# An audio tower on one core: gates of the last expert layer spread over partitions by DMA instead of by matrix products, and the second expert layer gated straight out of PSUM

## The chip, the cores and the metric

The kernel runs on one core of one Trainium2 chip. The metric is the time of one execution on the device, in microseconds; the median of several runs is compared. TensorE (PE), VectorE (DVE), ScalarE (ACT), GpSimd (POOL) and SyncE (SP) each follow a list of instructions of their own and meet at semaphores.

## The reference, cut to what matters

The input, x of 64 x 375 x 16, becomes 45 tokens of 64 features for each of 64 batch entries. Then come a softmax attention, a mixture with one of 32 experts per token, a second attention with phases, and, last, the part that the change touches: a shared three-layer network plus four experts of three layers, of which each token uses the two with the largest gate.

```python
# per expert e:
h = jax.nn.relu(jnp.einsum('baf,efh->ebah', x, eW1) + eb1)    # 64 -> 128
h = jax.nn.relu(jnp.einsum('ebah,ehg->ebag', h, eW2) + eb2)   # 128 -> 64
o = jnp.einsum('ebag,ego->ebao', h, eW3) + eb3                # 64 -> 64
y = shared_mlp(x) + sum over experts of gate_e * o_e          # + residual
```

The gate of a token and an expert is one number. It multiplies 64 features of h (the output of the second layer) and, beside them, the bias eb3. Features lie on partitions in this kernel and tokens along the free dimension, so a gate has to stand on 64 partitions before it can multiply.

## The kernel before, in words

The batch is cut into two halves (one on partitions 0 to 63, one on 64 to 127) and four chunks, numbered 0 to 3; a chunk is a tile of 128 partitions x 360 tokens (8 batch entries of 45). Every stage is a small function of the chunk number, defined once per engine, and the order of the calls on each engine is written out by hand in long lists. The table `psum_plan` gives every tile its PSUM bank and its place in that bank's sequence; `claim` waits until the tile that used the bank last is drained, `arrived` waits for a tile to be filled, `evacuated` for a tile to be drained. The list of every engine is followed strictly in order: an instruction that waits holds back all behind it.

The weights come in one packed array in three DMAs on SP's queue, the tokens in four more. After that SP has nothing to do until the four stores of `out` at the end.

The last stage goes like this. `gate_logits` (PE) for two chunks makes a group of gates; a chain of small DVE instructions (`gate_bias` to `gates_lo`, 128 x 48 or smaller) picks the two largest and leaves the gates, as a high and a low part, in `gp`. `gate_rows` (PE, L639) turns them into rows, so that the gates of a chunk stand on a few partitions with the tokens along them; `gates_out` (DVE, L1692) copies them to `gT`. `gate_spread(c, i)` (PE, L674) multiplies `gT` by a matrix of ones and zeros, `gsel`, which puts two gates on 64 partitions each, for the four tiles i of a chunk. Meanwhile `expert_first` (PE, L652 and L655, evacuated by `expert_out` on L1063 or L1700) and `expert_second` (PE, L666) make the second layer, which `second_out` (ACT, L1070) brings to SBUF as relu(h + eb2) in the tile `e2`. `gated` (DVE, L1708) multiplies the spread gates in PSUM by `e2`, and `expert_third` (PE, L692) sums the products in the bank of `("fin", c)`, together with `shared_third` (L682 for the gated bias `b3s`, L685 for the shared network). `finish` (DVE, L1713) adds the residual, and SP stores the chunk.

Elsewhere two places are named below. `bn_average` (PE, L450) starts a normalisation over all tokens: a chain between DVE and ACT (L1448, L983, L985, L1455, L990) has to end before `centre_late` (PE, L459) can go on, and `centre_early` (L455) and `router_bias` (L466) lie in between. `router_logits` is L475.

Of the kernel before, what the change touches and what calls it, by code (L numbers as in the profile page):

```python
# [8 lines left out]
PATCH, STRIDE, D = 16, 8, 64  # L9
TOK = (SEQ - PATCH) // STRIDE + 1  # L10
BLOCKS = TOK + PATCH // STRIDE - 1
P = 128
# [7 lines left out]
TT = 60  # L20
# [30 lines left out]
    ("eW3", 2 * D), ("eB3", P), ("gsel", HALVES * 2 * P),  # L51
# [14 lines left out]
def psum_plan():  # L66

    held = [  # L70
        ["setup", ("tok", 0), "fold1", ("var1", 1), ("var1", 3), ("pv", 0), ("cen2", 0), ("var2", 2), ("oh", 0), ("hid",
        0, 6), ("hid", 1, 3), ("hid", 2, 4), ("oh", 3), ("hid", 3, 4), ("k1", 0), ("k2", 0), ("hid", 3, 3), ("ret", 1),
# [12 lines left out]
        ("lg", 3), ("hid", 1, 5), ("hid", 0, 7), ("hid", 2, 6), ("hid", 3, 1), ("v3", 1), ("hid", 3, 2), ("st", 0),  # L85
# [6 lines left out]
        [("tok", 3), ("cen1", 3), ("q", 3), ("v", 1), ("pv+", 1), ("cen2", 2), ("hid", 0, 5), ("hid", 1, 0), ("hid", 1,  # L92
# [11 lines left out]
    ]  # L104
    plan = {}
    for b, tiles in enumerate(held):
        released = 0
        for use, tile in enumerate(tiles):
            plan[tile] = (b, use, released, tiles[use - 1] if use else None)
            released += not tile[0].endswith("+")  # L110
    return plan


def audio_tower_kernel(nc, xblk, wpack, out):
    plan = psum_plan()
    each = range(CHUNKS)
    with ExitStack() as ctx:
# [53 lines left out]
        b3s = sb("b3s", P, dt=F32R)  # L171
        router_bs = sb("router_bs", HALVES * NE, dt=F32R)
# [3 lines left out]
        e2 = sb("e2", 2, 4, CW)  # L176
# [9 lines left out]
        gp = sb("gp", CHUNKS, NT, P, dt=F32R)  # L186

        hl, x3, xk = q, x2, e2[:, 0]
# [33 lines left out]
        ONE_HOT_SPLIT, FIRST_SPLIT, IDENT_SPLIT, GSEL_SPLIT, SPLITS, EW1_SPLIT = 3, 11, 12, 13, 15, 17  # L222
        xh_ready = sem("xh_ready")
        x4h_ready, x4l_ready = ([sem(f"{n}{c}") for c in each] for n in ("x4h_ready", "x4l_ready"))
        xl_ready = [sem(f"xl_ready{c}") for c in each]
# [63 lines left out]
        def _(sp):  # L289
# [8 lines left out]
            for c in each:  # L298
                evacuated(sp, ("fin", c))
                sp.dma_start(out[:, c], res[:, c, :]).then_inc(out_stored, 16)  # L300
            sp.wait_ge(out_stored, 16 * CHUNKS)

        @block.tensor
        def _(pe):
# [327 lines left out]
            def gate_rows(c):  # L632

                pe.wait_ge(weights_split, IDENT_SPLIT)
                pe.wait_ge(gp_ready[c // 2], 1)
                t = ("gt", c)
                claim(pe, t)
                for u in range(NT):
                    last = mm(bank[plan[t][0]][:, 2 * u * TT:2 * (u + 1) * TT], gp[:, c, u, :],  # L639
                              ident_r[:, :].rearrange("p (s t) -> p s t", s=2)[:, :, 0:TT], start=True, stop=True)  # L640
                last.then_inc(full(t), 1)

# [44 lines left out]
            def expert_third(c, i):  # L687
# [3 lines left out]
                evacuated(pe, ("g", c, i))  # L691
# [26 lines left out]
            variance(0, 3)  # L718
            centre(1, h0, 1)
            fold_values()  # L720
            variance(1, 0)
            centre(1, h0, 2)
            variance(1, 1)
            fold_query()
            centre(1, h0, 3)
            variance(1, 2)
            query(0)
            variance(1, 3)
            query(1)
            scores(0)  # L730
            query(2)
            scores(1)
            scores(2)
            query(3)
            values(0)
            scores(3)
            values(1)
            values(2)
            turn(0)
            values(3)  # L740
            turn(1)
            weigh(0)
# [6 lines left out]
            router_bias(0)  # L749
            bn_average()  # L750
            centre_early(1)
            router_bias(1)
            centre_early(2)
            centre_early(3)
# [3 lines left out]
            centre_late(2)  # L758
# [1301 lines left out]
```

## Time and profile before

| | |
|---|---|
| median of 3 runs | 138.85 us (138.07 to 140.56) |
| the profiled execution's own time | 138.76 us |
| its span (first to last instruction) | 137.0 us |
| PE busy | 131.7 us, 96% |
| DVE busy | 93.1 us, 68% |
| ACT busy | 84.6 us, 62% |
| POOL busy | 30.5 us, 22% |
| granted TensorE clock | 1.00 |

The span is what the trace covers; 1.76 us of the execution's time lie around it. Busy shares are means over stages with different limits. The ends of matrix products are modelled, so a busy PE is not a PE that starts products as fast as it can.

### The profile page before, as it was taken

To read this page: it belongs to the slowest core of one execution; us is meant where nothing else is said; L and a number is where in the kernel's file an instruction comes from. 1 tells how busy PE (TensorE), PEld (TensorE's weight loads), DVE (VectorE), ACT (ScalarE), POOL (GpSimd) and SP (SyncE) were. 2 spreads that over 40 slices of the span, in tenths; PEclk is the share of its full clock that TensorE was granted. 3 is DMA by queue.
4 is the path that set the end of the run, shared out by engine and by line. 5 is a ranking of instruction groups with operands and counts; after the bars stand their busy time and mean duration, and the time that the engine had idled before them with its cause. 6 is when DMAs were issued, how large, how long until landed. Compare 5 with 4: busy or idle time off the path is not lost.

```text
span 137.0 us, 3825 instructions
## 1 busy us (share of the span) xinstructions
PE 131.7 (96%) x1510; PEld 81.1 (59%) x1510; DVE 93.1 (68%) x236; ACT 84.6 (62%) x174; POOL 30.5 (22%) x45
## 2 busy tenths in 40 slices
PE   6899999999999999999999999999999999999991
PEld 6844665897545867445465733657665677445650
DVE  0004779999656959765758444799966789957853
ACT  3038896645479763425898428999978996352400
POOL 5000049899902300870000001300000310000000
PEclk9999999999999999999999999999999999999999
DMA  4998000000000000000000000000000000000303
GB/s 90 411 467 366 0 5 0 5 0 0 7 2 0 5 0 0 0 5 0 0 5 0 5 0 0 7 0 5 5 2 0 5 0 0 5 0 0 110 0 108
DMA packets 1602, 5.55 MB, mean 40 GB/s; under 512 B 177, under 2 KB 817, under 8 KB 1457
## 3 DMA queue, kind: packets, MB, share of 16 engines
q1 hardware_dynamic: 1440, 4.93, 9.3%
q10 hardware_dynamic: 144, 0.38, 0.8%
q8 instruction: 12, 0.20, 0.6%
q14 instruction: 6, 0.04, 0.1%
HBM read 4.57 MB, written 0.74 MB: 39 GB/s over the span
## 4 chain that ended last, share of the span: by engine, by line
PE 86%; DVE 8%; ACT 2%; issue 1%; DVEq 0%
PE psum L520 8%; PE psum L373 8%; PE psum L666 8%; PE psum L652 5%; PE psum L500 5%; PE psum L330 4%; PE psum L692 3%; PE psum L532 3%; PE psum L704 3%; PE psum L510 2%; PE psum L674 2%; DVE e L1430 2%; PE psum L685 2%; PE psum L348 2%; PE psum L548 2%; PE psum L503 2%
## 5 line engine op out<-in xcount | busy, mean ns | idle before, releaser
L1297 POOL TENSOR_TENSOR xl<-x,xh 128x360 fp32r<-128x360 f32 x4 | 3.5, 887 | 45.9 <-DVE xh L1495 45.6
L373 PE MATMUL psum<-sq,W 128*128 128x360 f32 x32 | 12.7, 490 | 0.3 <-ACT sq L939 0.3
L945 ACT ACTIVATE rstd<-psum,eps 128x360 f32<-128x360 f32 x20 | 11.2, 558 | 2.8 <-PE psum L373 1.6
L666 PE MATMUL psum<-hid,W 128*64 128x360 f32 x64 | 12.6, 475 | 0.0
L520 PE MATMUL psum<-hid,W 128*64 128x360 f32 x64 | 12.3, 485 | 0.0
L1518 DVE TENSOR_SCALAR hid<-psum 128x360 f32<-128x360 f32 x17 | 8.5, 526 | 4.9 <-PE psum L510 4.9
L939 ACT ACTIVATE sq<-psum 128x360 f32<-128x360 f32 x16 | 7.4, 464 | 6.5 <-PE psum L348 4.8
L1070 ACT ACTIVATE e<-psum,W 128x360 f32<-128x360 f32 x16 | 8.4, 559 | 4.5 <-PE psum L666 4.3
L1013 ACT ACTIVATE hid<-psum 128x360 f32<-128x360 f32 x15 | 6.5, 471 | 7.1 <-PE psum L510 7.1
L1700 DVE TENSOR_SCALAR hid<-psum,W 128x360 f32<-128x360 f32 x19 | 10.3, 583 | 0.6 <-PE psum L655 0.6
L1388 DVE TENSOR_TENSOR x<-psum,rstd 128x360 f32<-128x360 f32 x16 | 8.3, 529 | 3.5 <-ACT rstd L949 3.3
L949 ACT ACTIVATE rstd<-rstd 128x360 f32<-128x360 f32 x20 | 9.9, 503 | 0.4
L1708 DVE TENSOR_TENSOR ge<-psum,e 128x360 f32<-128x360 f32 x16 | 7.7, 526 | 2.4 <-PE psum L674 2.3
L652 PE MATMUL psum<-xh,e1s 64*128 64x360 f32 x64 | 8.7, 349 | 0.0
L500 PE MATMUL psum<-xh,w1s 64*128 64x360 f32 x64 | 8.6, 345 | 0.0
L1284 POOL TENSOR_SCALAR e<-x 128x360 f32<-128x360 f32 x4 | 4.5, 1113 | 16.9 <-DVE x L1388 16.6
L373 PEld LDWEIGHTS psum<-sq,W 128*128 128x128 f32 x32 | 5.3, 188 | 4.4 <-issue 1.9
L666 PEld LDWEIGHTS psum<-hid,W 128*64 128x64 f32 x64 | 4.6, 136 | 4.6 <-issue 3.0
L1291 POOL TENSOR_TENSOR xl<-x,xh 128x360 fp32r<-128x360 f32 x4 | 3.7, 935 | 14.7 <-ACT xh L1000 7.6
L1378 DVE SCALAR_TENSOR_TENSOR z<-psum,tokW_centred,rstd 128x360 f32<-128x360 f32 x4 | 2.4, 592 | 6.7 <-ACT rstd L949 6.6
L1063 ACT ACTIVATE hid<-psum,W 128x360 f32<-128x360 f32 x13 | 6.7, 565 | 0.3 <-PE psum L655 0.2
L500 PEld LDWEIGHTS psum<-xh,w1s 64*128 64x128 f32 x64 | 5.3, 184 | 2.4 <-issue 1.6
(206 smaller groups left out, 305.0 us busy)
## 6 DMA issues: line engine op xcount, KB each, us to landing
W<-wpack SPq DMA_DIRECT2D x1, 2410.0 KB, 11.0
X<-xblk SPq DMA_DIRECT2D x3, 368.0 KB, 5.6
out<-X SPq DMA_DIRECT2D x4, 180.0 KB, 1.9
W<-wpack SPq DMA_DIRECT2D x1, 451.0 KB, 5.1
X<-xblk ACTq DMA_DIRECT2D x1, 368.0 KB, 4.0
W<-wpack SPq DMA_DIRECT2D x1, 129.5 KB, 3.7
```

Of the source, the lines that this page charges most:

```text
L373: mm(ps(t), w("mean"), sq[:, c, :], start=True, stop=True).then_inc(full(t), 1)
L500: mm(ps(pair[h]), w1s[half[h], i, m, :], xh[half[h], c, :], start=(i == 0), stop=False)
L520: last = mm(ps(t, half[h]), w("W2", m * D, D), hid[:, c % 2, h * MT + m, :], start=False, stop=(m == MT - 1))
L652: mm(ps(pair[h]), e1s[half[h], i, x * P:(x + 1) * P], x4h[half[h], c, :], start=(i == 0), stop=False)
L666: last = mm(ps(t, half[j]), w("eW2", x * D, D), hid[:, c % 2, h * EX + x, :], start=True, stop=True)
L945: f(rstd[:, c, :], ps(t), ACT.Ln, bias=eps[:, 0:1]).then_inc(free(t), 1)
L949: f(rstd[:, c, :], rstd[:, c, :], ACT.Exp, scale=-0.5).then_inc(rstd_ready[i], 1)
L1070: f(e2[:, c % 2, i, :], ps(t), ACT.Relu, bias=w("eb2", i % 2, 1)).then_inc(free(t), 1)
L1388: tt(by_batch(dst[:, c, 0:CW]) if i > 1 else xa[:, c, :, 0:TOK], by_batch(ps(t)), by_batch(rstd[:, c, :]), ALU.mult).then_inc(free(t), 1)
L1518: ts(hid[:, c % 2, i, :], ps(t), 0.0, None, ALU.max).then_inc(free(t), 1)
L1700: ts(hid[:, c % 2, h * EX + x, :], ps(t), w("eb1", x, 1), 0.0, ALU.add, ALU.max).then_inc(free(t), 1)
L1708: tt(ge[:, c % 2, i, :], ps(t), e2[:, c % 2, i, :], ALU.mult).then_inc(free(t), 1)
```

## The change

What it does:

- `gate_rows` leaves every gate in two forms of rows. Rows 0 to 31 of the tile are for `gT` as before (a rounded part and its remainder), and rows 32 to 39 hold the eight whole gates of a chunk, as the sum of two products: `gp` and a new `gp2` that has the remainder. Each chunk takes 6 products instead of 3.
- `gate_rows_out` (ACT in all four chunks) copies rows 32 to 39 (8 x 360) to SBUF, in the tensor `q`, and signals `rows_ready`.
- SP, in `spread_gates(c, i)`, issues two DMAs for each tile i: each reads one row of 360 gates, 1,440 bytes, and writes it to 64 partitions of `gsp`. That is 8 DMAs per chunk and 32 in all, and `gate_spread` with its 16 products is gone.
- `second_out` is gone. `gated` reads the second layer in PSUM and computes max(h, -eb2) * gate, which is (relu(h + eb2) - eb2) * gate. The missing eb2 * gate is put back by the gated bias: eb3 becomes eb3 + eb2 @ eW3, which `third_bias` (PE), `third_bias_out` (DVE) and `split_third_bias` (POOL) compute once, near the normalisation.
- `gated` now waits for the product, for `spread[c][i]` (both DMAs) and, in chunks 2 and 3, for the bank of two chunks before; `spread_gates` of chunks 2 and 3 waits until the `gated` that read the same place of `gsp` is done.
- The bank table and the order of the calls on every engine are written anew, and some copies change their engine.

The core of the diff:

```diff
+        b3f = sb("b3f", P)
+        least2 = sb("least2", 2)
-        e2 = sb("e2", 2, 4, CW)
+        gsp = sb("gsp", 2, 4, CW)
+        SENT = 4
+        gp2 = sb("gp2", SENT, NT, P, dt=F32R)
...
+            def spread_gates(c, i):
+                sp.wait_ge(rows_ready[c], 1)
+                if c >= 2:
+                    evacuated(sp, ("e2", c - 2, i))
+                for j in range(2):
+                    row = 32 + 2 * i + j
+                    sp.dma_start(gsp[half[j], c % 2, i, :],
+                                 q[row:row + 1, c, 0:CW].rearrange("p (o n) -> p o n", o=1).broadcast_to([1, D, CW]))\
+                        .then_inc(spread[c][i], 16)
...
+            def third_bias():
+
+                pe.wait_ge(w_loaded[2], 16)
+                claim(pe, "b3p")
+                b = bank[plan["b3p"][0]]
+                for h in range(HALVES):
+                    for pair in range(2):
+                        for r in (0, D):
+                            last = mm(b[r:r + 2 * HALVES * EX, D * (1 - h):D * (2 - h)],
+                                      w("eb2s", (pair * 2 + h) * 2 * HALVES * EX, 2 * HALVES * EX),
+                                      w("eW3", pair * D, D), start=(pair == 0), stop=(pair == 1))
+                last.then_inc(full("b3p"), 1)
...
-                pe.wait_ge(gp_ready[c // 2], 1)
+                pe.wait_ge(gp_ready[c // 2], 2 if c < SENT else 1)
...
+                    last = mm(at, gp[:, c, u, :], columns, start=True, stop=(c >= SENT))
+                    if c < SENT:
+                        last = mm(at, gp2[:, c, u, :], columns, start=False, stop=True)
...
+            def gate_rows_out(c):
+                t = ("gt", c)
+                arrived(act, t)
+                f(q[32:40, c, 0:CW], ps(t, slice(32, 40)), ACT.Copy).then_inc(rows_ready[c], 1)
...
+            def third_bias_out():
+                arrived(dve, "b3p")
+                b = bank[plan["b3p"][0]]
+                ts(least2[:, :], w("eb2"), -1.0, None, ALU.mult)
+                for r in (0, D):
+                    rows = slice(r, r + 2 * HALVES * EX)
+                    last = tt(b3f[rows, :], b[rows, 0:P], w("eB3", rows=rows), ALU.add)
+                last.then_inc(free("b3p"), 1)
...
             def gated(c, i):
-                t = ("g", c, i)
+                t = ("e2", c, i)
                 arrived(dve, t)
-                evacuated(dve, ("e2", c, i))
+                dve.wait_ge(spread[c][i], 32)
                 if c >= 2:
                     arrived(dve, ("fin", c - 2))
-                tt(ge[:, c % 2, i, :], ps(t), e2[:, c % 2, i, :], ALU.mult).then_inc(free(t), 1)
+                stt(out=ge[:, c % 2, i, :], in0=ps(t), scalar=least2[:, i % 2:i % 2 + 1], in1=gsp[:, c % 2, i, :],
+                    op0=ALU.max, op1=ALU.mult).then_inc(free(t), 1)
...
-            gate_spread(3, 0)
-            gate_spread(2, 0)
...
+            spread_gates(0, 0)
+            spread_gates(0, 2)
```

SP's list before: the loads (L291 to L296) and then the stores (L300).

```order
L291 DMA W<-wpack 128x259
L292 DMA X<-xblk 128x736
L293 DMA W<-wpack 128x902
L295 DMA X<-xblk 128x736 x2
L296 DMA W<-wpack 128x4820
L300 DMA out<-X 128x360 x4
```

And now: 32 DMAs of a row of gates (L306) stand between the loads and the stores (L312).

```order
L293 DMA W<-wpack 128x259
L294 DMA X<-xblk 128x736
L295 DMA W<-wpack 128x902
L297 DMA X<-xblk 128x736 x2
L298 DMA W<-wpack 128x4884
L306 DMA gsp<-q 64x1x360 x32
L312 DMA out<-X 128x360 x4
```

A store, and each row DMA of chunks 2 and 3, is thus behind all row DMAs of the chunks before it.

PE's list before, from behind the rows of the second group of gates (L639, `gate_rows` of chunks 2 and 3) to the end. L674 is `gate_spread`, L666 `expert_second`, L692 `expert_third`, L682 and L685 `shared_third`.

```order
L674 MATMUL psum<-route,gsel 128x360
L666 MATMUL psum<-hid,W 64x360 x2
L692 MATMUL psum<-ge,W 64x360 x2
L666 MATMUL psum<-hid,W 64x360 x4
L692 MATMUL psum<-ge,W 64x360
L666 MATMUL psum<-hid,W 64x360 x2
L674 MATMUL psum<-route,gsel 128x360 x8
L682 MATMUL psum<-route,b3s 128x360
L685 MATMUL psum<-h,W 64x360 x2
L682 MATMUL psum<-route,b3s 128x360
L685 MATMUL psum<-h,W 64x360 x2
L692 MATMUL psum<-ge,W 64x360 x8
```

Now, the last rows of the list (L731 with L734 is `shared_third`, L715 `expert_second`, L741 `expert_third`). Between `gate_rows` of chunk 3 and the first of them now stand, besides three tiles of the second and third layer, five calls of `expert_first` and one of `shared_second`.

```order
L662 MATMUL psum<-z,W 128x360 x2
L731 MATMUL psum<-route,b3s 128x360
L734 MATMUL psum<-h,W 64x360 x2
L715 MATMUL psum<-hid,W 64x360 x2
L741 MATMUL psum<-ge,W 64x360
L715 MATMUL psum<-hid,W 64x360 x4
L741 MATMUL psum<-ge,W 64x360 x2
L731 MATMUL psum<-route,b3s 128x360
L734 MATMUL psum<-h,W 64x360 x2
L715 MATMUL psum<-hid,W 64x360 x8
L741 MATMUL psum<-ge,W 64x360 x7
```

The eight spreads of chunks 2 and 3 (L674 x8) are gone from the place ahead of `shared_third`; and where `expert_second` was over before `shared_third` of chunk 2, the last four tiles of it of chunks 2 and 3 (L715 x8) now come right before the last seven products of the third layer, which wait for row DMAs through `gated`.

DVE's list at the start of the second group's chain of gates before (L1561 `gate_bias`, L1568 to L1596 the next small steps, L1700 `expert_out`, L1553 `s2_out`, L1708 `gated`):

```order
L1561 TENSOR_TENSOR gl<-psum,W 128x48
L1568 TENSOR_REDUCE gs<-gl 128x12
L1572 TENSOR_TENSOR gl<-gl,gs 128x48
L1708 TENSOR_TENSOR ge<-psum,e 128x360
L1700 TENSOR_SCALAR hid<-psum,W 128x360 x3
L1576 TENSOR_REDUCE gs<-ga 128x12
L1700 TENSOR_SCALAR hid<-psum,W 128x360 x2
L1580 RECIPROCAL gs<-gs 128x12
L1700 TENSOR_SCALAR hid<-psum,W 128x360
L1584 TENSOR_TENSOR ga<-ga,gs 128x48
L1553 TENSOR_SCALAR h<-psum,W 128x360
L1588 TENSOR_REDUCE gs<-ga 128x12
```

And the same place now (L1610 is `gate_bias`, L1789 the new `gated`, the rest small steps):

```order
L1611 TENSOR_TENSOR gl<-psum,W 128x48
L1618 TENSOR_REDUCE gs<-gl 128x12
L1789 SCALAR_TENSOR_TENSOR ge<-psum,least,gsp 128x360
L1622 TENSOR_TENSOR gl<-gl,gs 128x48
L1789 SCALAR_TENSOR_TENSOR ge<-psum,least,gsp 128x360
L1626 TENSOR_REDUCE gs<-ga 128x12
L1630 RECIPROCAL gs<-gs 128x12
L1634 TENSOR_TENSOR ga<-ga,gs 128x48
L1789 SCALAR_TENSOR_TENSOR ge<-psum,least,gsp 128x360
L1638 TENSOR_REDUCE gs<-ga 128x12
L1642 TENSOR_TENSOR gc<-ga,gs 128x48
L1646 TENSOR_TENSOR gc<-gc,W 128x48
```

The evacuations of the first layer that stood inside the chain before `gates_lo` have gone to other places or to ACT; four `gated`, each with a wait for a DMA, stand there now.

## Rows read from the trace of the kernel before

**Rows 1.** The page: busy time, share of the span and instructions

```profile
PE 131.7 (96%) x1510; PEld 81.1 (59%) x1510; DVE 93.1 (68%) x236; ACT 84.6 (62%) x174; POOL 30.5 (22%) x45
```

**Rows 2.** The page: chain that ended last, shares by engine

```profile
PE 86%; DVE 8%; ACT 2%; issue 1%; DVEq 0%
```

**Rows 3.** The same chain in order of time: start, length in us, engine, line

```profile
101.35 0.61 PE psum L629 x4
101.96 0.75 PE psum L348 x4
102.71 1.36 PE psum L666 x8
...
104.84 0.81 PE psum L639 x6
...
106.33 0.55 PE psum L674 x3
...
111.45 0.33 PE psum L652 x4
...
115.30 0.69 PE psum L674 x3
...
117.91 0.76 PE psum L685 x4
118.66 0.60 PE psum L666 x4
...
123.09 0.36 PE psum L674
123.45 0.61 PE psum L639 x6
124.06 0.22 PE psum L674
...
128.06 1.52 PE psum L674 x8
...
131.62 1.88 PE psum L692 x12
```

**Rows 4.** The same chain at the normalisation, 38 to 40 us

```profile
38.03 0.54 ACT q L977
38.57 0.58 ACT q L990
39.19 0.87 PE psum L459 x2
```

**Rows 5.** Groups by line: busy us, mean ns of one, idle before

```profile
L1070 ACT ACTIVATE e<-psum,W 128x360 f32<-128x360 f32 x16 | 8.4, 559 | 4.5 <-PE psum L666 4.3
L1708 DVE TENSOR_TENSOR ge<-psum,e 128x360 f32<-128x360 f32 x16 | 7.7, 526 | 2.4 <-PE psum L674 2.3
L1713 DVE SCALAR_TENSOR_TENSOR X<-psum,W,X 128x360 f32<-128x360 f32 x4 | 2.4, 593 | 2.1 <-PE psum L692 2.1
L475 PE MATMUL psum<-W,x 128*64 128x64 f32 x48 | 2.3, 230 | 0.0
```

**Rows 6.** DVE in order of time: ends of the two chains of gates

```profile
103.91 0.26 DVE L1687 TENSOR_TENSOR gp<-gsum,gp 128x96 fp32r<-128x96 f32 x1
...
109.54 0.21 DVE L1561 TENSOR_TENSOR gl<-psum,W 128x48 f32<-128x48 f32 x1 [0.55 <-PE psum L612]
...
121.80 0.26 DVE L1687 TENSOR_TENSOR gp<-gsum,gp 128x96 fp32r<-128x96 f32 x1
```

**Rows 7.** SP in order of time: start and length of its issues

```profile
0.74 0.38 SPq L291 DMA_DIRECT2D W<-wpack  x1
...
3.33 0.50 SPq L296 DMA_DIRECT2D W<-wpack  x1
```

**Rows 8.** The page: bandwidth by slice, and DMA issues with KB and us to landing

```profile
GB/s 90 411 467 366 0 5 0 5 0 0 7 2 0 5 0 0 0 5 0 0 5 0 5 0 0 7 0 5 5 2 0 5 0 0 5 0 0 110 0 108
...
out<-X SPq DMA_DIRECT2D x4, 180.0 KB, 1.9
```

More of the change, by code:

```diff
@@ L854, in _ @@
-            scores_pair(1)
+            expert_first(1, 1)
             expert_first(1, 2)
             shared_second(0)
+            expert_second(0, 0)
+            expert_first(0, 2)
+            expert_second(1, 0)
+            scores_pair(1)
+            expert_first(0, 3)
+            expert_first(1, 3)
             retrieve_pair(1)
-            expert_first(1, 3)
+            gate_rows(0)
+            centre(4, h3, 2)
             shared_second(1)
-            centre(4, h3, 2)
-            expert_second(1, 2)
@@ L862, in _ @@
-            expert_second(0, 1)
-            variance_and_centre(4, 2, h3, 3)
-            gate_rows(0)
-            gate_rows(1)
-            variance(4, 3)
-            gate_spread(0, 0)
-            gate_spread(0, 2)
-            gate_spread(1, 0)
-            expert_second(1, 1)
-            expert_second(1, 3)
-            gate_logits(2)
-            expert_second(0, 3)
-            gate_logits(3)
-            shared_first(1)
+            variance_and_centre(4, 2, h3, 3)
+            expert_second(0, 2)
@@ L876, in _ @@
+            variance(4, 3)
+            gate_rows(1)
+            shared_third(0)
+            gate_logits(2)
+            expert_second(0, 1)
+            gate_logits(3)
+            expert_second(0, 3)
+            shared_first(1)
+            expert_third(0, 0)
+            expert_second(1, 2)
+            expert_third(0, 2)
             expert_first(2, 0)
+            shared_second(2)
             expert_first(2, 1)
             expert_first(2, 2)
+            shared_third(1)
+            expert_third(0, 1)
@@ L879, in _ @@
+            expert_second(1, 1)
+            expert_third(0, 3)
+            expert_second(2, 0)
+            gate_rows(2)
+            gate_rows(3)
+            expert_third(1, 0)
+            expert_third(1, 2)
+            expert_second(1, 3)
+            expert_first(2, 3)
             expert_first(3, 0)
             expert_first(3, 1)
-            expert_first(2, 3)
-            shared_second(2)
             expert_first(3, 2)
             expert_first(3, 3)
-            gate_spread(1, 2)
@@ L898, in _ @@
[L898 to L903 removed]
+            expert_second(3, 2)
+            expert_third(2, 0)
+            expert_third(1, 3)
+            shared_third(3)
             expert_second(2, 1)
[L905 to L906 removed]
+            expert_second(2, 3)
             expert_second(3, 1)
[L908 to L909 removed]
@@ L925, in _ @@
-            expert_third(3, 2)
             expert_third(2, 3)
@@ L1678, in gates_hi @@
             def gates_hi(g):
                 dve.wait_ge(gate_step[g], 14)
-                dve.wait_ge(gp_clear, 1)
-                gates, hi, _ = gate_parts(g)
-                nc.vector.tensor_copy(hi, gates).then_inc(gate_step[g], 1)
+                dve.wait_ge(gp_clear, 2)
+                step = 4 if 2 * g < SENT else 8
+                gates, parts = gate_parts(g, 16 // step)
+                nc.vector.tensor_copy(parts[:, :, 0:16:step, :], gates).then_inc(gate_step[g], 1)
             def gates_lo(g):
@@ L1685, in gates_lo @@
                 dve.wait_ge(gate_step[g], 15)
-                gates, hi, lo = gate_parts(g)
-                tt(lo, gates, hi, ALU.subtract).then_inc(gp_ready[g], 1)
+                gates, parts = gate_parts(g, 2)
+                tt(parts[:, :, 1:16:8, :], gates, parts[:, :, 0:16:8, :], ALU.subtract).then_inc(gp_ready[g], 1)
+                if 2 * g < SENT:
+                    gates, parts = gate_parts(g, 1)
+                    sums = gp2[:, :, :, :].rearrange("p c u (s g) -> p (c u) s g", g=HALVES * EX)
+                    tiles = slice(g * GT // 4, (g + 1) * GT // 4)
+                    tt(sums[:, tiles, 4:5, :], gates, parts[:, :, 0:1, :], ALU.subtract).then_inc(gp_ready[g], 1)
@@ L1914, in _ @@
             gated(1, 2)
-            gated(1, 1)
-            expert_out(2, 3, 0)
-            gated(0, 1)
             top_rank(1)
@@ L1936, in _ @@
             gates_lo(1)
-            gated(0, 3)
-            gated(1, 3)
-            gates_out(3)
-            finish(0)
+            gated(1, 1)
+            expert_space(2)
+            expert_out(2, 2, 1)
+            finish(0)
+            gates_out(2)
+            gates_out(3)
+            gated(1, 3)
+            expert_out(2, 3, 1)
+            expert_space(3)
+            expert_out(3, 0, 1)
+            expert_out(3, 1, 0)
+            expert_out(3, 2, 0)
+            gated(2, 0)
+            expert_out(3, 3, 0)
             s2_out(3, 0)
-            gates_out(2)
-            finish(1)
+            expert_out(3, 2, 1)
+            s2_out(3, 1)
+            gated(2, 2)
+            expert_out(3, 3, 1)
             gated(3, 0)
             gated(3, 2)
-            gated(2, 0)
-            gated(2, 2)
             gated(2, 1)
+            gated(2, 3)
+            finish(1)
             gated(3, 1)
             gated(3, 3)
-            gated(2, 3)
             finish(2)
@@ L2041, in pack_weights @@
         put("eb2", a["L1_ffn_eb2"][x][:, None], D * (x % 2), x // 2)
+        for h in range(HALVES):
+            for r in range(2):
+                put("eb2s", a["L1_ffn_eb2"][x][:, None], D * (x % 2), (((x // 2) * 2 + h) * 2 + r) * HALVES * EX + h * EX + x)
     return pack
```

541 lines of the change are left out of this document (272 added, 269 removed), and 53 rows, old and new, of the table held.

## The prediction

> **What bounds the kernel now.** I read the page's busy times first: PE 96% of the span, DVE 68%, ACT 62% [rows 1]. Since ends of products are modelled, the next view is the chain that ended last: 86% of it is PE and 8% DVE [rows 2]. The same chain in order of time shows where the change acts: from 101 us to 133.5 us it is PE piece after piece, with the 16 spreads (L674) among them [rows 3]. The exception nearby is the normalisation just before 39 us, where DVE and ACT carry the chain [rows 4]. So a product that leaves PE after 85 us is worth its whole length, work that leaves ACT or DVE is worth nothing by itself, and a new wait on PE costs its whole length.
>
> The profiled execution took 138.76 us with a span of 137.0, 0.1 us under the median of 138.85; the sum is made against 138.76.
>
> **The change part by part.**
>
> *Spreads removed.* The five pieces of L674 on the chain are 0.55 + 0.69 + 0.36 + 0.22 + 1.52 = 3.34 us for 16 products [rows 3]. All lie in PE's unbroken stretch: -3.3 us.
>
> *More products in `gate_rows`.* 6 products took 0.81 us once and 0.61 us once [rows 3], so 0.10 us each where nothing changes ahead of them. 12 more: +1.2 us, on PE's path.
>
> *`third_bias`.* Eight fp32 products of 64 columns. The nearest row is L475 with the same columns, 48 records in 2.3 us [rows 5], and two records make one product, so 8 are 0.8 us. They stand behind `bn_average`, where PE has filling work until the normalisation lets `centre_late` go: ACT's second ReLU (0.58 us from 38.57) ends just before the second L459 at 39.19 [rows 4]. The fill may now end some tenths later than the first ReLU. Against that, `weighed_out(3)`, which stood between the two ReLUs (0.54 us at 38.03), now runs ahead of L983, while ACT waits for the chain. Its removal gives up to -0.5; the bias costs 0, or +0.8 if its cover is gone. I take -0.2 for both, since the fill only lacks some 0.3 us.
>
> *`second_out` removed.* 8.4 us of ACT [rows 5], in exchange for four copies of 8 x 360; at most 0.56 each like L1070 itself. ACT (62% busy [rows 1]) is hardly on the chain, 2% [rows 2], so 0. What it buys is that tiles of the second layer need no copy before `gated`; their banks are now held until the gates have come, and PE's order has been spread accordingly.
>
> *`gated`.* The form with two operations takes 0.59 us against 0.53 (L1713 against L1708 [rows 5]): 16 x 0.06 = +1.0 us of DVE, which waits about that long for spreads now. 0.
>
> *The first group of gates.* `gate_rows(0)` began at 104.84. L629 (0.61), L348 (0.75) and the L666 of 1.36 us, that stood ahead of it [rows 3], are behind it now, as are a centring and variance pair of the size of L348's, and one more tile of the second layer too (0.60): together 0.61 + 0.75 + 1.36 + 0.75 + 0.60 = 4.1 us, so PE arrives at 100.8. DVE left the gates at 104.17 [rows 6]; four large operations ahead of that have gone elsewhere (two `expert_out`, two `add_h3`, about 0.5 each by L1713 and L1708 less their overlap) and one small one (0.26) came: 102.4, or 101.3 if the waits in between go too. PE waits 0.5 to 1.6 us; I take 0.8, because part of those waits was for ACT, which has less to do. The wait is in front of everything, so +0.8.
>
> *The second group.* Its chain ran from 109.54 to 122.06, 12.5 us [rows 6], with 14 large operations of DVE between the small ones. Now there are four, all `gated`, and one small step more: 12.5 - 10 x 0.5 + 0.26 = 7.8 us. The chain starts when the second `gate_logits` is done, at 109.5 before. Ahead of that are now three spreads (0.55) and four tiles of the second layer (0.60 each) fewer, and more of these: the row products (0.6), one `shared_third` (0.76 for L685 and 0.36 for L682, by a spread of the same shape) and the wait of 0.8 [rows 3]: 109.5 - 0.55 - 2.4 + 0.6 + 1.1 + 0.8 = 109.1. So the gates are ready at 116.9. PE has until `gate_rows(2)` four tiles of the second layer (2.4), four products of the third (0.30 each by L692, 1.2), three `expert_first` (0.5 each: 0.33 for L652, half of it for L655), one `shared_first` (0.76), one `shared_second` (0.6), one `shared_third` (1.1) and some four changes of shape at 0.15, the excess of a first piece over a later one: 8.2 us, so 117.3. Nothing to add, and hardly a reserve.
>
> *The row DMAs.* One moves 64 x 1,440 = 92,160 bytes. No row of this trace shows a DMA that reads one partition for all its packets, nor one that both reads and writes SBUF. Bounds for the pace of the queue: below, what SP takes to issue, six loads of which the first starts at 0.74 and the sixth at 3.33, so 0.52 each [rows 7]; above, if all packets of a DMA had to come out of one partition at one engine's share of the best slice, 467/16 = 29 GB/s, 3.16 us each [rows 8]. From issue to landing a store of twice the bytes took 1.9 us [rows 8]. I take 0.52 and 1.9, as the store is the nearest row: its packets have the same 1,440 bytes. The rows of chunk 0 are copied by 102.9; its eight DMAs land from 105.3 to 108.4. The first `gated` makes DVE wait a microsecond; behind it queue both `normalise` for the second `gate_logits`, which PE reaches some 2 us later, so 0. Chunk 1 starts at about 107.6, when ACT comes to its copy; its first two pairs land at 110.0 and 111.1, before the second chain asks for them (111.5 and 112.6). For chunks 2 and 3, whose first rows end at 118.0, 16 DMAs start at 118.5 and the last lands at 118.5 + 15 x 0.52 + 1.9 = 128.2. It is needed when the last tile of the second layer ends, seven products of the third layer (2.1 us) before PE's end. That end was 133.9 (L692's last piece, 131.62 + 1.88 for 12 of 16 records [rows 3], and the rest) and comes 1.3 us earlier by these terms: 132.6, less 2.1 is 130.5. Reserve 2.3 us; the pace may rise to 0.67 us. The queue also holds the stores, which come later: 0.
>
> Sum: -3.3 + 1.2 - 0.2 + 0.8 = -1.5, so 138.76 - 1.5 = **137.3 us**. The end (third layer, two `finish`, store) keeps its form. Bounds within this course: L639's share halved, no wait at the first group and half a microsecond from the ReLU give -3.2, 135.6; the full 1.6 us of wait, a bias without cover and a microsecond at `gate_rows(2)` give +1.6, 140.4.
>
> **The rivals.**
>
> *The row DMAs are slower than SP issues them, and become the bound.* Everything turns on the pace t of the SP queue, and DVE's strict order makes it worse: `gated(1, 2)` waits inside the second chain of gates. At t = 0.9, chunk 0 is through at 110.1, the second pair of chunk 1 lands at 115.6 less 0.9 = 114.7, 2.1 us late, the gates follow, PE stands about 1.8 us, and the last row lands at 120.4 + 13.5 + 1.9 = 135.8 instead of 130.5: +5.3, 142.6 us. At 1.0 it is 145.1. Slower by over 2% from t = 0.85. For it: 16 engines read the same few partitions; against it: bulk loads moved 467 GB/s [rows 8], 0.2 us for such a DMA.
>
> *One source partition serves one stream.* At 3.16 us each, 32 DMAs from 102.9 on end at 153.4 if two of them go side by side, at 204 if not; with the last `gated`, third layer, `finish` and store (3.8 us) and 1.8 around the span that is 159 to 210 us. No row speaks for or against it: the loads and stores touch all partitions.
>
> The Trainium skill (SBUF — State Buffer, section on the DMA port swizzle) says that DMA bandwidth goes by how many of 16 ports the partitions reach, about 27 GB/s a port, with four neighbouring partitions (and their like 32 away) on one port. Rows 32 to 35 would share one port and rows 36 to 39 another, 3.4 us a DMA and two at a time, which by that page is this rival's lower case, an estimate of about 162 us. The page's measurements are of transfers whose engines, too, were few, so I don't make it the likeliest.
>
> *The new order is worth more, or less, than the edit.* All lists are rewritten, and a prediction by parts doesn't see waits between 42 and 84 us. PE is never idle there now, so a gain is hardly to be had and a loss can be. Against a large one: the work in this stretch is the same. Worth -1 to +2: 136.3 to 139.3, inside the forecast's bounds; as a loss beyond them, 141 to 143.
>
> **How the numbers follow.** The forecast's course (135.6 to 140.4) gets 0.62; a pace between 0.67 and 1.0 (139 to 145) 0.16; the single source (159 and more) 0.13; a worse order beyond the bounds 0.04; a better one, under 135.6, 0.05. The range from 135.6 to 143.5 leaves out the single source, the better order and a part of the slow pace, 0.2 together. Of the forecast's course 0.12 lies under 136.0, which with the better order makes 0.17 for faster by over 2%; slower by over 2% (above 141.5) are the single source, most of the slow pace and the worse order, 0.30; 0.53 remain. The three runs before spread by 1.8%, so 2% is about what such a measurement tells from no change.
>
> **What would show it.** After: no L674; `gate_rows` at about 1.2 us for a chunk pair; a wait of under 1.6 us on PE at the first `gate_rows`, from the small steps of DVE; SP issues about 0.5 us apart in blocks of eight and sixteen, landing within 2 us; ACT under 80 us busy; DVE's waits before `gated` short except for the first. Wrong it would be if `gated` waited for DMAs again and again, if DMA issues took several microseconds to land, or if PE showed waits before 84 us that it has not now.

## The result, and the profile after

The changed kernel takes **187.43 us** (median of 4 runs, 186.31 to 190.86) against 139.70 for the kernel before in the same comparison: 1.349 times as long, 95% interval 1.343 to 1.355. The forecast was 137.3, the range 135.6 to 143.5. Ratios here leave executions out that were disturbed, which show a longer span for the same program. The profiled execution took 186.31 us with a span of 184.5.

The page of the changed kernel, the lines that answer to [rows 1], [rows 2] and [rows 8]: busy times; the granted clock of PE by slices of 4.6 us (tenths of 2.4 GHz); bandwidth by slice; the chain's shares by engine; then the two groups of DMAs.

```profile
PE 145.6 (79%) x1522; PEld 84.3 (46%) x1522; DVE 93.3 (51%) x237; ACT 81.8 (44%) x166; POOL 32.2 (17%) x48
...
PEclk9999999999999999999999996579559996965585
...
GB/s 165 443 390 0 4 0 4 5 2 0 4 0 4 2 0 4 4 0 4 4 0 5 9 26 45 48 38 42 49 42 24 29 47 42 42 48 53 43 97 81
...
PE 55%; SPq 27%; DMA 10%; DVE 5%; issue 2%; ACT 1%; DVEq 0%
...
gsp<-q SPq DMA_DIRECT2D x32, 90.0 KB, 8.7
out<-X SPq DMA_DIRECT2D x4, 180.0 KB, 3.8
```

PE fell from 96% of the span to 79%, and the chain, 86% PE before, is now 37% SP's issues and DMAs. A row DMA lands 8.7 us after its issue (the median), not 1.9. While they run alone, 24 to 53 GB/s move, about a tenth of what the loads at the start reach; the last two slices have the stores in them. SP in order of time says how long this lasts:

```profile
103.77 69.70 SPq L306 DMA_DIRECT2D gsp<-q  x32
173.51 9.12 SPq L312 DMA_DIRECT2D out<-X  x4
```

32 DMAs in 69.7 us are 2.18 us each, with one pause. The end of the chain in order of time has the pause and the last DMA:

```profile
125.48 8.77 DMA gsp<-q
...
134.34 0.60 DVE ge L1789
...
135.18 0.97 PE psum L701 x4
...
137.05 1.40 PE psum L734 x4
...
140.64 0.25 PE psum L674
...
141.49 0.47 ACT q L1089
141.97 0.46 SPq L306
...
149.64 3.43 SPq L306
...
170.56 8.88 DMA gsp<-q
...
179.53 0.60 DVE ge L1789
...
180.18 1.47 PE psum L741 x2
```

From 103.8 to 179.5 us the end is set by this queue, but for 7.7 us in the middle: sixteen DMAs, of which the last is issued by 136.8, a stop until the rows of chunk 2 exist (141.97), sixteen more, 8.9 us to land, and one `gated`, one pair of third-layer products and `finish` behind it. Who pays can be seen on DVE, in order of time around the second chain of gates (which [rows 6] has at 109.54 to 122.06), with the idle time before an instruction in brackets:

```profile
112.33 0.59 DVE L1789 SCALAR_TENSOR_TENSOR ge<-psum,least,gsp 128x360 f32<-128x360 f32 x1 [6.91 <-DMA gsp<-q]
...
117.36 0.59 DVE L1789 SCALAR_TENSOR_TENSOR ge<-psum,least,gsp 128x360 f32<-128x360 f32 x1 [3.11 <-DMA gsp<-q]
117.86 0.20 DVE L1611 TENSOR_TENSOR gl<-psum,W 128x48 f32<-128x48 f32 x1
...
130.35 0.59 DVE L1789 SCALAR_TENSOR_TENSOR ge<-psum,least,gsp 128x360 f32<-128x360 f32 x1 [3.69 <-DMA gsp<-q]
...
134.34 0.59 DVE L1789 SCALAR_TENSOR_TENSOR ge<-psum,least,gsp 128x360 f32<-128x360 f32 x1 [2.81 <-DMA gsp<-q]
...
138.13 0.20 DVE L1743 TENSOR_TENSOR gp<-gsum,gp 128x48 fp32r<-128x48 f32 x1
```

Each `gated` up to 134 us waits for its DMA, and since DVE works in order, the small steps of the second gates queue behind: that chain takes 20.5 us instead of the 7.8 forecast and ends at 138.3. PE is later still. Its next products of `expert_first` (L701) wait for the `gated` at 134.34, and with what stands behind them it comes to `gate_rows` of chunk 2 (L674) only at 140.6, 2.3 us after the gates. Both lists are held by the same DMAs, and together they make the queue's pause. By group:

```profile
L1789 DVE SCALAR_TENSOR_TENSOR ge<-psum,least,gsp 128x360 f32<-128x360 f32 x16 | 9.3, 592 | 51.2 <-DMA gsp<-q 45.3
L715 PE MATMUL psum<-hid,W 128*64 128x360 f32 x64 | 18.3, 636 | 16.2 <-DVE ge L1789 12.7
```

The second layer's product L715 takes 636 ns where L666 took 475 before: with PE waiting for its banks, the granted clock goes from 1.00 to a mean of 0.59 between 110 and 120 us, that is, most of that stretch at the lower level, 1.2 GHz, and wavers until the end. It adds little to the time, as from 104 us on PE is on the chain in two places only. Behind the `gated` at 134.34 the clock is at the lower level (a mean of 0.50 up to 138 us), and the pieces of L701, L704, L731 and L734 take 0.97, 0.30, 0.60 and 1.40 us where x1 below, with the clock at 1.00, has 0.53, 0.16, 0.36 and 0.76: 1.5 us. Behind the last DMA stand 1.47 us of products at the lower level. By these figures the clock is worth some 2 us of the 48, an estimate.

### The profile page after: what moved, and what is told of

The parts are those of the page before. It is cut to its first block, busy times and chain, and to the rows that moved or that the text cites. A ratio compares the mean times of both kernels' runs of the same rounds, so it can differ in the third digit from the quotient of the medians.

```text
span 184.5 us, 3864 instructions
## 1 busy us (share of the span) xinstructions
PE 145.6 (79%) x1522; PEld 84.3 (46%) x1522; DVE 93.3 (51%) x237; ACT 81.8 (44%) x166; POOL 32.2 (17%) x48
## 3 DMA queue, kind: packets, MB, share of 16 engines
q1 hardware_dynamic: 4000, 7.91, 37.8%
## 4 chain that ended last, share of the span: by engine, by line
PE 55%; SPq 27%; DMA 10%; DVE 5%; issue 2%; ACT 1%; DVEq 0%
SPq L306 26%; DMA gsp<-q 10%; PE psum L553 6%; PE psum L406 6%; PE psum L533 4%; PE psum L363 3%; PE psum L701 3%; PE psum L753 2%; PE psum L565 2%; PE psum L543 2%; PE psum L488 2%; PE psum L581 2%; PE psum L715 1%; DVE e L1480 1%; PE psum L413 1%
## 5 line engine op out<-in xcount | busy, mean ns | idle before, releaser
L1789 DVE SCALAR_TENSOR_TENSOR ge<-psum,least,gsp 128x360 f32<-128x360 f32 x16 | 9.3, 592 | 51.2 <-DMA gsp<-q 45.3
L715 PE MATMUL psum<-hid,W 128*64 128x360 f32 x64 | 18.3, 636 | 16.2 <-DVE ge L1789 12.7
L715 PEld LDWEIGHTS psum<-hid,W 128*64 128x64 f32 x64 | 5.8, 174 | 23.8 <-DVE ge L1789 15.4
L1331 POOL TENSOR_TENSOR xl<-x,xh 128x360 fp32r<-128x360 f32 x4 | 3.5, 886 | 73.9 <-ACT xh L1029 49.2
L741 PE MATMUL psum<-ge,W 128*64 128x360 f32 x32 | 12.7, 689 | 3.2 <-DVE ge L1789 3.2
L553 PE MATMUL psum<-hid,W 128*64 128x360 f32 x64 | 12.2, 483 | 0.0
L979 ACT ACTIVATE rstd<-psum,eps 128x360 f32<-128x360 f32 x20 | 11.2, 558 | 2.2 <-PE psum L406 1.9
L701 PE MATMUL psum<-xh,e1s 64*128 64x360 f32 x64 | 10.2, 397 | 1.8 <-DVE ge L1789 1.6
L662 PE MATMUL psum<-z,W 64*128 64x360 f32 x16 | 4.0, 578 | 6.8 <-DVE ge L1789 6.8
L1105 ACT ACTIVATE hid<-psum,W 128x360 f32<-128x360 f32 x15 | 7.9, 557 | 2.7 <-PE psum L704 2.7
L1568 DVE TENSOR_SCALAR hid<-psum 128x360 f32<-128x360 f32 x15 | 7.4, 526 | 3.4 <-PE psum L543 3.4
L741 PEld LDWEIGHTS psum<-ge,W 128*64 128x64 f32 x32 | 4.7, 199 | 9.3 <-issue 4.9
L701 PEld LDWEIGHTS psum<-xh,e1s 64*128 64x128 f32 x64 | 5.8, 201 | 6.5 <-issue 6.3
```

The source lines that it names most:

```text
L553: last = mm(ps(t, half[h]), w("W2", m * D, D), hid[:, c % 2, h * MT + m, :], start=False, stop=(m == MT - 1))
L701: mm(ps(pair[h]), e1s[half[h], i, x * P:(x + 1) * P], x4h[half[h], c, :], start=(i == 0), stop=False)
L715: last = mm(ps(t, half[j]), w("eW2", x * D, D), hid[:, c % 2, h * EX + x, :], start=True, stop=True)
L741: last = mm(ps(t, half[1 - h]), w("eW3", pair * D, D), ge[:, c % 2, i, :], start=False, stop=(pair == 1))
L979: f(rstd[:, c, :], ps(t), ACT.Ln, bias=eps[:, 0:1]).then_inc(free(t), 1)
L1789: stt(out=ge[:, c % 2, i, :], in0=ps(t), scalar=least2[:, i % 2:i % 2 + 1], in1=gsp[:, c % 2, i, :], op0=ALU.max, op1=ALU.mult).then_inc(f ...
```

## Experiments

Ten kernels. Theory A: a DMA that spreads one SBUF partition is limited by its source. Theory B: by the queue, the number of packets, or SBUF on both sides. Theory C, in the first expectations only: a source that is read again and again is slow to issue.

**m1: row DMAs alone.** Three single DMAs, then nine kinds of eight DMAs of 64 x 1,440 bytes (64 x 360 in stage 9), each stage begun when the last has landed; no arithmetic at all.

```diff
+ stage(3, [one(32 + k) for k in range(8)])        # rows 32 to 39
+ stage(4, [one(4 * k) for k in range(8)])         # rows 0, 4 .. 28
+ stage(5, [one(32)] * 8)
+ stage(6, [one(32 + k % 4) for k in range(8)])    # rows 32 to 35
+ stage(7, [a[half[k % 2], 0:CW] for k in range(8)])
+ stage(8, [hbm(32 + k) for k in range(8)])
+ stage(9, [one(32 + k)[:, :, 0:90] for k in range(8)], 90)
+ stage(10, [one([0, 64, 4, 68, 8, 72, 12, 76][k]) for k in range(8)])
+ stage(11, [one([0, 32, 1, 33, 2, 34, 3, 35][k]) for k in range(8)])
```

> Not the tower: a kernel that only makes DMAs on SP, in twelve stages, each waited for before the next; its output is not the reference's. A DMA has 64 packets of 1,440 bytes. Stages: 0 one DMA from partition 32; 1 one DMA from 64 partitions; 2 one from a row of HBM; then eight DMAs each: 3 from partitions 32 to 39 one each (as in the changed kernel); 4 from partitions 0, 4, 8 to 28; 5 all from partition 32; 6 from 32 to 35; 7 from 64 partitions; 8 from rows of HBM; 9 as 3 with a quarter of the bytes; 10 from 0, 64, 4, 68, 8, 72, 12, 76; 11 from 0, 32, 1, 33, 2, 34, 3, 35. In the changed kernel 32 row DMAs took about 2.2 us each. Theory A, the source: all packets of a DMA read one partition, and near neighbours share its path. Then stage 3 takes 16 to 20 us, 5, 6 and 11 at least as long, up to 28, and 4, 7, 8 and 10 at most 7 us. Theory B, SBUF to SBUF is slow by the packet whatever the source: 3, 4, 5, 6, 7, 10, 11 all take 16 to 20 us, 8 at most 7. Theory C, a source that is repeated is slow to issue: 3, 4, 5, 6, 8, 10, 11 take 16 to 20 us, only 7 at most 7, and 9 as long as 3.

Stages 3 to 11, one line each: start and end, length, (DVE, POOL), clock, busy share of the 16 DMA engines, GB/s.

```profile
17.82:45.20 27.38, 0.00 (x0) 0.00 (x0) 1.00 0.77 27
45.21:59.21 14.00, 0.00 (x0) 0.00 (x0) 1.00 0.67 53
59.23:88.36 29.13, 0.00 (x0) 0.00 (x0) 1.00 0.81 25
88.37:117.52 29.15, 0.00 (x0) 0.00 (x0) 1.00 0.81 25
117.53:124.02 6.49, 0.00 (x0) 0.00 (x0) 1.00 0.48 114
124.04:131.44 7.40, 0.00 (x0) 0.00 (x0) 1.00 0.58 100
131.46:139.19 7.73, 0.00 (x0) 0.00 (x0) 1.00 0.42 24
139.21:153.52 14.31, 0.00 (x0) 0.00 (x0) 1.00 0.68 52
153.54:182.67 29.13, 0.00 (x0) 0.00 (x0) 1.00 0.81 25
```

Stage 3 takes 27.4 us and not the 16 to 20 expected: in this order the rows of one group of four follow each other, as m2 below bears out. From its fourth DMA on SP's issue ends only about when an older DMA lands (the fourth at 23.2 us, where the first lands at 23.4; the fifth at 26.6 and the second at 26.8), so about four are under way. Within stage 3 the issues (shortest, median and longest in ns) show the pace:

```profile
L99 SPq DMA_DIRECT2D b<-a x4: 723/3416/3423, 19.0 to 26.7; - x4
```

That is 92,160 / 3.42 = 27 GB/s. From 64 partitions or from HBM the same bytes in the same packets go at SP's own 0.64 us, so neither the number of packets nor the destination is it, and as the rows of HBM are read 64 times too, Theory C falls. A quarter of the bytes from the same rows lands 0.73 us apart instead of 3.1: the time goes by the bytes out of the partition, at least down to SP's own pace. Four neighbours are like one partition (stage 6), and so are 0 to 3 together with 32 to 35 (stage 11). The Trainium skill (SBUF — State Buffer, section on the DMA port swizzle) says just that, one port of about 27 GB/s for four neighbours and their like 32 away, and the trace agrees. If nothing but the ports counted, eight rows on eight ports would run at the pace of the issues, as expected; measured are 14.0 and 14.3 us for eight, on eight even ports (stage 4) and on even and odd (stage 10). They land 1.3 us apart, so ports apart are worth a factor of 2 to 2.6, not eight. Part of that is the queue: each lands about 5.3 us after its issue, and four under way make 1.3 us each, an estimate that fits.

**x1: no row DMAs.** The changed kernel without the 32 DMAs and the waits for them.

```diff
-                dve.wait_ge(spread[c][i], 32)
-                    sp.dma_start(gsp[half[j], c % 2, i, :], q[row:row + 1, c, 0:CW] ...)
+            dve.memset(gsp[:, 1], 1.0)
```

> The changed kernel without the 32 row DMAs and the waits for them: gated multiplies by what stands in the tile already, so the gates are left out of the products of the third layer; everything else is there. If the row DMAs alone made the kernel slow, this takes 136 to 139 us, as the prediction's sum said for row DMAs that arrive in time. Rival: other parts (the doubled gate rows, the held PSUM banks, the new order) cost too; then it is above 141 us and PE shows waits before the gates.

139.56 us (8 runs) against 138.71: ratio 1.006 (1.003 to 1.008). The DMAs are thus worth 187.4 - 139.6 = 47.9 us, all of the loss. But the rest of the change, at transfers that cost nothing, is no gain either, where -1.5 was forecast. With no DMA in the way the forecast of both groups holds: gates written by 101.5 and 116.9 us, PE at `gate_rows(2)` at 117.64 (forecast 117.3), and `gated` hardly waits:

```profile
L1781 DVE SCALAR_TENSOR_TENSOR ge<-psum,least,gsp 128x360 f32<-128x360 f32 x16 | 9.2, 586 | 2.5 <-PE psum L734 1.3
```

**x2: the same DMAs from 64 partitions.**

```diff
-                    row = 32 + 2 * i + j
-                                 q[row:row + 1, c, 0:CW].rearrange(...).broadcast_to([1, D, CW]))
+                    sp.dma_start(gsp[half[j], c % 2, i, :], q[half[j], c, 0:CW])
```

> The changed kernel with each row DMA replaced by a copy of 64 partitions to 64 partitions of SBUF, same number, bytes and packets; the gates are wrong by it. Theory A (one source partition): the pace falls to what SP issues, 0.4 to 0.6 us, and the kernel takes 136 to 141 us. Theory B (SBUF to SBUF): still about 2.2 us a DMA and 180 to 190 us. Theory C (repeated source): as A.

Three of its four runs are 139.51 to 141.79, ratio 1.015 (1.004 to 1.026). The fourth took 206.66 us at a mean granted clock of 0.565; it has no trace, and its cause is not known. The profiled one, of 141.79, ends its first 32 products at 15.04 us where the kernel before has 13.00, a late load that no edit touches; 139.51 is the better number. Count, bytes, destination, queue and waits are those of the changed kernel, so 46 to 48 us hang on the source alone. Its DMAs and its `gated`:

```profile
L1786 DVE SCALAR_TENSOR_TENSOR ge<-psum,least,gsp 128x360 f32<-128x360 f32 x16 | 9.2, 588 | 3.7 <-DMA gsp<-q 1.4
...
gsp<-q SPq DMA_DIRECT2D x32, 90.0 KB, 2.1
```

**x3: rows four partitions apart.** The eight whole gates are written to partitions 32, 36, ... 60 (full computation).

```diff
-                    row = 32 + 2 * i + j
+                    row = 32 + 4 * (2 * i + j)
-                f(q[32:40, c, 0:CW], ps(t, slice(32, 40)), ...)
+                f(q[32:64, c, 0:CW], ps(t, slice(32, 64)), ...)
```

> The changed kernel with the eight whole gates of a chunk on partitions 32, 36, 40 to 60 instead of 32 to 39 (one small DVE instruction more for each group). Theory A with a path shared by four neighbours: eight paths instead of two, the pace falls to a quarter, about 0.55 us, and the kernel takes 137 to 142 us. Theory A with the single partition or the whole block of 32 as the narrow place, B and C: no change, 183 to 191 us.

161.67 us (159.73 to 164.17). Between the profiled runs, 159.73 and 186.31, it is better by 27 us, so which partitions the rows lie on does matter, and it is still 21 us off x1, where 137 to 142 us in all were expected: 32 DMAs in 45.3 us, 1.4 each with the pause, and 1.3 us apart at landing as in stage 4 of m1.

```profile
L1792 DVE SCALAR_TENSOR_TENSOR ge<-psum,least,gsp 128x360 f32<-128x360 f32 x16 | 9.3, 591 | 25.0 <-DMA gsp<-q 22.8
...
gsp<-q SPq DMA_DIRECT2D x32, 90.0 KB, 5.6
```

**m2: the kernel's order, and two queues, alone.**

```diff
+ for k, row in enumerate([32, 33, 36, 37, 34, 35, 38, 39]): sp.dma_start(b[...], one(row))
+ both = {1: [4 * k for k in range(8)], 2: [32, 33, 32, 33, 34, 35, 34, 35]}   # even k by SP, odd k by ACT
+ sp.dma_start(scratch[:, :], a[32:40, 0:CW])      # to HBM
+ for k in range(8): sp.dma_start(b[half[k % 2], k, 0:CW], hbm(k))
+ for k in range(4): sp.dma_start(b[:, k, 0:CW], pair(2 * k))
```

> DMAs of 64 x 1,440 bytes by themselves, as in the first such kernel, eight to a stage: rows 32, 33, 36, 37, 34, 35, 38, 39 in the changed kernel's own order; rows 0, 4, ... 28 issued half by SP and half by ACT; rows 32 to 35 twice, again half by each; a store of eight rows to HBM and eight broadcasts from there; the same by four DMAs of two rows for 128 partitions; four plain copies of 128 partitions. Theory A (rows of one group of four neighbours are one stream of 3.4 us a DMA, two groups overlap, and a queue holds about four DMAs): 17 us for the first stage (2.2 each, as in the kernel), about 8 us for the second since two queues hold twice as many, 27 us for the third whatever the queues, the store to HBM 2 us, then 0.64 us a DMA and 3 us to land. Theory B (the queue and its 16 engines set the pace, not the source): 27 us for the first, 8 us for the second and about 14 us for the third, since a second queue halves it.

Stages in this order, the last being four plain copies of 128 partitions:

```profile
7.94:29.71 21.77, 0.00 (x0) 0.00 (x0) 1.00 0.73 34
29.73:40.90 11.17, 0.00 (x0) 0.00 (x0) 1.00 0.66 66
40.92:70.20 29.28, 0.00 (x0) 0.00 (x0) 1.00 0.80 25
70.22:71.58 1.36, 0.00 (x0) 0.00 (x0) 1.00 0.04 8
71.60:78.62 7.02, 0.00 (x0) 0.00 (x0) 1.00 0.38 105
78.63:97.02 18.39, 0.00 (x0) 0.00 (x0) 1.00 0.11 40
97.03:101.16 4.13, 0.00 (x0) 0.00 (x0) 1.00 0.50 179
```

The kernel's order alternates between 32 to 35 and 36 to 39. The stage takes 21.8 us, as the 17 expected left out the landing of the first. The eight DMAs land over 16.1 us after the first has, 2.3 us apart, and in the kernel the first sixteen over 33.9 us, 2.3 apart too, so nothing else in the kernel slows them; in plain order (m1, stage 3) the same rows landed 3.1 apart. A second queue does nothing for rows of one group (29.3 us, as Theory A has it). For rows on eight groups it gives 11.2 us instead of 14.0, not the 8 expected: they land 0.9 us apart and not 1.3, so the depth of one queue is a part of why ports apart don't run side by side, and not all of it. The engines are 66% busy there, at 66 GB/s; what holds them is open.

**x4: rows by way of HBM** (full computation).

```diff
+                sp.dma_start(scratch[8 * c:8 * c + 8, :], q[32:40, c, 0:CW]).then_inc(bounced[c], 16)
+                sp.wait_ge(bounced[c], 16)
-                                 q[row:row + 1, c, 0:CW]...
+                                 scratch[row + j:row + j + 1, :]...
```

> The changed kernel with the eight rows of a chunk stored to HBM first and spread from there; 32 spreading DMAs as before, output the same. Theory A (the source partitions in SBUF cost the 48 us): the spreads run at 0.64 us each and land in 3 us; each chunk starts 2 us later for the store. The time falls from 187.4 to about 143 us (141 to 146), the rest above 139.6 being gated waits for the later start of chunks 1 to 3. Theory B (a spread by 64 short packets is slow wherever its source lies): over 155 us.

144.36 us (143.75 to 147.25), ratio 1.041 (1.037 to 1.046). The store costs 1.4 to 1.9 us, then the spreads go at SP's pace:

```profile
L1799 DVE SCALAR_TENSOR_TENSOR ge<-psum,least,gsp 128x360 f32<-128x360 f32 x16 | 9.3, 590 | 9.8 <-DMA gsp<-scratch 8.4
...
gsp<-scratch SPq DMA_DIRECT2D x32, 90.0 KB, 2.7
```

43 of the 48 us come back with the same 32 DMAs from another source. The other 5 are waits of `gated`: a chunk's gates need the store and 2.7 us more.

**x5 and x6: the early order of before.** In x1 (for x5) and x4 (for x6), PE, ACT and DVE get the order of before up to the attention's last weighing, with its banks.

```diff
             scores(0)
-            scores(1)
             query(2)
+            scores(1)
+            scores(2)
+            query(3)
             values(0)
-            query(3)
-            scores(2)
...
```

> The changed kernel without its row DMAs, with the order of before on PE, ACT and DVE from the first tokens to the attention's last weighing (up to about 35 us), and its banks there. It leaves the gates' rows out of the product, as the kernel without row DMAs did. Theory A (the 1.0 us by which the changed kernel reaches the batch normalisation later, 36.46 against 35.41, is the new order in the softmax stretch, where DVE is what the chain runs through): 138.5 us, 1.0 less than the 139.56 of the kernel without row DMAs. Theory B (the delay is made up or taken elsewhere before the gates, so that order early does not matter): 139.5 us.

> Both edits: rows spread from HBM and the early order of before; the full computation. Theory A: 1.0 us under the kernel with the HBM rows alone, about 142 us. Theory B: the same as that kernel.

x5: 139.07 us, ratio 1.004 (1.002 to 1.006) against x1's 1.006; x6: 144.56 against x4's 144.36, no difference. The expected 1.0 us is there where it was made: from the start of the tokens to the end of the weighing x5 takes 27.85 us, x1 28.94, before 27.98. From there to the end of `centre_late` x5 needs 8.73 and x1 7.91: of 1.1 us won, 0.8 are given back at the normalisation, which DVE and ACT carry. 0.3 us remain in the profiles and by the ratios, 0.5 by the medians; the two intervals overlap, so even that is not clear of the noise, and in x6 nothing is seen of it.

**x7 and x8: two terms of the sum, each alone in the kernel before.** x7 drops the 16 spreads (and leaves the gates out of `gated`); x8 issues each product of `gate_rows` twice.

```diff
-            gate_spread(0, 0)        (x7: all 16)
+                    for k in range(2):        (x8: around the product in gate_rows)
```

> The kernel before, in its own order, without its 16 spreading products (they and their tiles are left out; gated multiplies the second layer's output with itself, so it leaves the gates out). If the first term of the sum is right as a property of PE's path, -3.3 us: about 135.4 against 138.7. If the spreads were also cover for gated and for the second layer's evacuation, which end later than they, less: -1.5 to -2.5, that is 136.2 to 137.2.

> The kernel before with each product of gate_rows issued twice into the same tile (12 more products; the gates come doubled). If 0.10 us each is right: +1.2, about 139.9. If they cost less, as the trace of the changed kernel has it (0.8 us for six in its first chunk, as before for the first six): +0.6 to +0.9, about 139.4.

x7: 136.69 us, ratio 0.986 (0.984 to 0.988), -2.0 us. x8: 140.76, ratio 1.016 (1.011 to 1.021), +2.0 by the medians; its four shorter spans, 138.0 to 138.5 against 136.6 to 137.1, say +1.3, and so does its chain, where the two pieces of `gate_rows` grew from 1.42 to 2.76 us. Pieces of x7's chain show where the rest of its 3.3 us stayed:

```profile
106.17 0.82 PE psum L633 x4
107.00 0.83 PE psum L633 x4
...
115.10 0.41 PE psum L649
...
129.23 2.22 PE psum L659 x13
```

L633 (0.82 + 0.83) is the L666 that stood in one piece of 1.36 behind the first spreads, and the third layer's last piece is 2.22 where 1.88 stood [rows 3], with a record more. Summed over the chain from 100 us on, the third layer takes 0.34 more, the second 0.24, `gate_rows` 0.20 and the bias of `shared_third` 0.44, and 0.2 are gaps: 1.4 of the 3.34.

## Why the prediction was wrong, by its own steps

**The row DMAs: the step that failed.** "I take 0.52 and 1.9, as the store is the nearest row" sized both the pace and the landing from DMAs that touch all partitions. Measured: 2.18 and 8.7. The upper bound, 3.16 us, was near what one source gives (3.42, m1), and with it at hand the course was the second rival's: that rival's range, 159 to 210 us, holds 187.4, and it got 0.13. Its cheaper end has two DMAs fully side by side, 1.6 us each; they overlap only in part and land 2.1 to 2.3 apart. The rest is the pause of 5 us. The prediction had one half of it under its first rival ("`gated(1, 2)` waits inside the second chain of gates") and worked it out only up to 1.0 us a DMA; the other half, PE's own products that wait for `gated`, it did not have, and that one ended 2.3 us later. The argument against the slow pace, bulk loads at 467 GB/s, was none: such a load writes 128 partitions. What should have weighed more was that the trace had no row at all for the operation on which 32 instructions of the new path rest. The Trainium skill's rule (same page and section), set aside in the prediction with the reason that the engines, too, were few where it was measured, was right on the port; the 162 us drawn from it were too low by the partial overlap and the pause.

**Spreads removed, -3.3.** Mis-sized: -2.0 (x7). A piece of the chain holds the change of shape into it as well, and that stays when the piece goes: the next piece pays it.

**`gate_rows`, +1.2.** Right in the order of before: +1.3 (x8). In the changed kernel's own order it was too small. There the first two chunks are turned one by one, and from the first product to what follows the pieces take 0.78, 0.85 and, for chunks 2 and 3 together, 1.48 us (x1 and the changed kernel alike), 3.1 in all against 1.3 before: +1.8.

**`third_bias` and the ReLU, -0.2.** Right for the two together: from the start of `bn_average` to `centre_late` the chain takes 3.47 us in x1 and 3.75 before (35.44 to 39.19); the bias stands in it with 0.56, not 0.8.

**`second_out`, 0; `gated`, +1.0 of DVE, 0.** Right: in x1 ACT is 2% of the chain, as before (81.7 us busy, not the under 80 forecast), and L1789 takes 592 ns against 526, 16 x 0.066 = 1.06, with DVE waiting 2.5 us before it in x1.

**The first group, +0.8.** The gates were forecast for 102.4 and come at 102.29, but PE comes at 102.39, not 100.8, so it waits for nothing. It is late because of the new order, below.

**The second group, 0.** Right where transfers are free (x1: 7.3 us for the chain, 7.8 forecast); in the changed kernel it takes 20.5, by the DMA waits.

**The new order.** Counted as worth -1 to +2 and left out of the sum: it costs 1.7 us by the gates. The changed kernel starts its tokens at 6.38 us as before, ends the weighing at 35.30 instead of 34.36, and retrieves last at 102.34 instead of 100.66. The row DMAs, which begin at 103.8, have no part in it: in x1 the way from the start of the tokens to there is 1.6 us longer than before too. "Waits between 42 and 84 us" was the wrong place to look for the first microsecond: it is in the softmax stretch before 35 us, which DVE carries. Its first `row_max` is 0.4 us later there than before (22.85 against 22.48), and 0.3 us it idles for the third tile of scores, which now comes after `values(0)`. Undoing the order brings back 0.5 us of time at most (x5). The other 0.7, between 35 and 101 us, was not tested.

The sum of what is not DMA is thus -2.0 + 1.3 and +1.7 for the stretch ahead of the gates (the ReLU in it), +1.0 us, against +0.8 measured in x1. The terms are measured in kernels of different order, and with the +1.8 of `gate_rows` as the changed kernel has it they make +1.5, so the agreement is a rough one. As even free transfers don't gain, no version of this kernel that ran here beats the one before; x7 says why the idea could not give much, since 2.0 us is all that the spreads cost, and `gate_rows` takes 1.3 of it back.

## What to carry to other kernels

A DMA that reads a single SBUF partition moved 27 GB/s here, with the DMA engines 81% busy: to spread one row over 64 partitions costs 3.4 us per 90 KB from SBUF and 0.64 from HBM in a row of such DMAs. So ask of each new DMA how many partitions it reads; a narrow destination in SBUF was not tested. When the trace has no row for an operation on which the new path rests, take the forecast from the bound whose resource it uses, not from the row that looks most like it. And a consumer in an in-order list makes such a slow transfer everyone's: the 27 small steps of the second gates stood behind waiting multiplications.

## What the runs showed of the hardware that was not expected

Eight row DMAs on eight ports, or on even and odd ones, still take 14 us, and 11 us from two queues, with the engines 66 to 68% busy at 52 to 66 GB/s. A DMA whose source is two rows of HBM, each for 64 partitions (180 KB), takes 4.6 us, where two DMAs of one row each take 1.75 together: the 16 engines were 11% busy in that stage, about two of them, as many as the source has rows. The Trainium skill (DMA: Bandwidth & Descriptors, section on why a DMA increments its semaphore by 16 and not by 1) sets the number of engines by a divisor common to the slowest dimensions above 1 of source and destination, here 2, and the trace agrees. And other traffic suffers: of the four stores of the output, 1.9 us to land before [rows 8], the two that are issued behind row DMAs still under way take 5.8 and 6.0 in the changed kernel and 4.5 and 4.0 with the rows apart (x3); the other two take 1.8 to 1.9 in both.
